# Hi products ahead of lo products in three steps of an eight-core attention and mixture-of-experts kernel

## The chip, the cores and the metric

One Trainium2 chip, all 8 cores, one launch. Every core runs the same program on its own share of the batch; the cores don't talk to each other. The metric is the device time of the slowest core in microseconds (us), as the median over several executions.

## What is computed

Four residual stages on x of shape 16 x 256 x 128, in float32. Each adds the layer norm of a branch to x:

```python
x = x + _layernorm(_L0_attn_ref(_layernorm(x), w_qkv, w_out, b_out))    # 16 heads of 64, softmax
x = x + _layernorm(_L0_ffn_ref(_layernorm(x), ...))    # shared + 8 experts of 256, gated by top 2
x = x + _layernorm(_L1_attn_ref(_layernorm(x), ...))   # linear attention with a decay, 16 heads of 8
x = x + _layernorm(_L1_ffn_ref(_layernorm(x), ...))    # shared + 16 experts of 64, gated by top 2
```

Each core has two of the 16 sequences (the two "streams", n = 0 and 1). All experts are computed for all tokens; a gate of zero drops what was not chosen.

## The kernel before

**Split products.** TensorE (PE) multiplies the large matrices in a float32 format of reduced precision. To keep the accuracy, an operand is split into a hi part (the rounded value) and a lo part (value minus hi), and one product becomes three matmuls that add up in PSUM: hi times hi, hi times lo, lo times hi (`product`, lines 147 to 152; every matmul has a weight load, PEld, of its own). The weights' parts are made once. An activation's parts are made in two steps for each tile: ScalarE (ACT) rounds the tile to the hi part, then VectorE (DVE) or GpSimd (POOL) subtracts hi from the tile. So lo always comes after hi.

**Steps and engines.** The order of the work of each engine is written out by hand as a list of steps; an engine runs its steps in this order and waits on semaphores for what others make. PSUM has 8 banks, and a table (HOMES, line 92) gives each result its bank; PE's helper `take` (line 416) waits until the bank's last user has been read. Three kinds of PE steps read an activation that has just been split:

- `scores(g)` (line 464), 16 times: scores of a pair of heads. hi is made by ACT's `qk_hi` (line 954), lo by DVE's `qk_lo` (line 1616). Twelve matmuls: for each half q of the queries, (hi, hi), (hi, lo), (lo, hi), each for two heads, which run as a pair on two halves of the rows.
- `project_out(g)` (line 508), 16 times: one `product` with the output weights. hi: ACT's `o_hi` (line 981); lo: DVE's `o_lo` (line 1629).
- `down(m)` (line 583), 28 times (18 in the first expert layer, 10 in the second): one or two products of the gated hidden tile (two in all but m = 18 and 23) with the down weights. hi: ACT's `h_hi` (line 1022); lo: POOL's `h_lo` (line 1345). For 8 steps late in the second layer (the table HALF_NO) POOL makes only the second half of lo, and DVE's `h_lo_half` (line 1813) the first half, with a semaphore of its own. The last step of a stream in the second layer has two bias matmuls ahead (line 596).

Each of these steps waits at its head for both parts. The steps are numbered, and `down(17)` is the last of the first expert layer, `down(26)` and `down(27)` the last two of the kernel. After the last `down` of a stream, ACT copies the sum to SBUF (`make_outT`, lines 991 and 995), PE transposes it back (line 523), and DVE takes the statistics of the layer norm (line 1490), from which POOL makes the inverse deviation (line 1306); in the last stage DVE then normalizes (`last_norm`, line 1557), adds (line 1567), and the result is stored.

Of the kernel before, what the change touches and what calls it, by code (L numbers as in the profile page):

```python
# [30 lines left out]
N = 256  # L31
# [4 lines left out]
PAIRS = HEADS // 2  # L36
# [5 lines left out]
STEPS = (2 * (E0 + 1), E1 // 2 + 1)  # L42
# [7 lines left out]
W_RING = 4  # L50
# [7 lines left out]
GROUPS = ([[s, s + 1] for s in range(0, STEPS[0], 2)], [[0]] + [[s, s + 1] for s in range(1, STEPS[1], 2)])  # L58
# [10 lines left out]
HALF_NO = {m: i for i, m in enumerate(m for m in MAPS if m > FIRST1 + 1)}  # L69
# [3 lines left out]
def last_group(layer, n):  # L73
    return M_NO[layer, n, len(GROUPS[layer]) - 1]
# [69 lines left out]
    return ap.bitcast(F32)  # L144


def product(pe, out, w, x, start=True, stop=True):

    (wh, wl), (xh, xl) = w, x
    pe.matmul(out, wh, xh, start=start, stop=False)  # L150
    pe.matmul(out, wh, xl, start=False, stop=False)  # L151
    return pe.matmul(out, wl, xh, start=False, stop=stop)  # L152


class Steps:
# [14 lines left out]
def build(nc, a, out):  # L170
    with ExitStack() as ctx:  # L171
        def sb(name, shape, dt=F32):
            return ctx.enter_context(nc.sbuf_tensor(name, shape, dt))

        def sem(name):
            return ctx.enter_context(nc.semaphore(name))

        def hi_lo(make, name, shape):
            return [make(f"{name}_{k}", shape, F32R) for k in ("hi", "lo")]


        x = sb("x", [P, STREAMS, TT, P])
# [11 lines left out]
        down_w = [hi_lo(sb, f"down{layer}", [P, STEPS[layer], P]) for layer in range(2)]  # L194
# [33 lines left out]
        with ExitStack() as late_ctx:  # L228
# [5 lines left out]
            h_w = [hi_lo(lsb, f"hw{i}", [P, 2 * N]) for i in range(W_RING)]  # L234
# [39 lines left out]
        qk_done, qk_hi_done, qk_lo_done = sem("qk_done"), sem("qk_hi_done"), sem("qk_lo_done")  # L274
# [3 lines left out]
        pv_done, o_hi_done, o_lo_done, proj_out_done = sem("pv_done"), sem("o_hi_done"), sem("o_lo_done"), sem("proj_out_done")  # L278
# [6 lines left out]
        map_done, h_done, h_hi_done, h_lo_done = sem("map_done"), sem("h_done"), sem("h_hi_done"), sem("h_lo_done")  # L285
# [5 lines left out]
        kv2_ready, h_lo_half_done = sem("kv2_ready"), sem("h_lo_half_done")  # L291
# [40 lines left out]
        def at(what, *key):  # L332
            return bank[home(what, *key)]
# [79 lines left out]
        def _(pe):  # L413
            held, waited = {}, {}

            def take(what, *key, until):


                b = home(what, *key)
                for release in held.get(b, ()):  # L420
                    pe.wait_ge(*release)
                held[b] = until
                return bank[b]

            def weights_ready(sem, count):
                if count > waited.get(sem.name, 0):
                    pe.wait_ge(sem, count)
                    waited[sem.name] = count

            def expert_weights(layer, i, s):  # L430

                if layer == 0:
                    weights_ready(chunk0_lo_done, 3 * (2 * i + s // 9) + s % 9 // 3 + 1)
                else:
                    weights_ready(chunk1_lo_done, 3 * i + s // 3 + 1)
# [15 lines left out]
            def project_qk(g):  # L451
                n, p = divmod(g, PAIRS)
                if p == 0:
                    yT_wait(0, n)
                if g in (0, PAIRS // 2):
                    pe.wait_ge(qkw_lo_done, 1 if g == 0 else 4)
                b = take("qk", g, until=[(qk_lo_done, g + 1)])
                rhs = [k[:, :] for k in yT[n]]
                product(pe, b[:, 0:N], [k[:, p, :] for k in wq], rhs)
                if g == 0:  # L460
                    pe.wait_ge(qkw_lo_done, 2)
                product(pe, b[:, N:], [k[:, p, :] for k in wk], rhs).then_inc(qk_done, 1)

            def scores(g):
                pe.wait_ge(qk_hi_done, g + 1)
                pe.wait_ge(qk_lo_done, g + 1)
                s = [take("score", 2 * g + head, until=[(exp_done, 2 * g + head + 1)]) for head in range(2)]
                hi, lo = qk[g % 2]
                for q in range(2):
                    for i, (wt, xt) in enumerate(((hi, hi), (hi, lo), (lo, hi))):  # L470
                        for head in range(2):
                            r = slice(DH * head, DH * head + DH)
                            ins = pe.matmul(s[head][:, q * N:(q + 1) * N], wt[r, q * P:(q + 1) * P],  # L473
                                            xt[r, N:], start=(i == 0), stop=(i == 2))
                ins.then_inc(s_done, 1)

            def project_v(n, v):
                half, t = divmod(v, 2)
                if v == 0:
                    yT_wait(0, n)  # L480
                    if n == 0:
                        pe.wait_ge(vow_lo_done, 1)
                b = take("v", n, v, until=[(v_read, 4 * n + v + 1)])
                cols = slice(half * INNER // 2, (half + 1) * INNER // 2)
                product(pe, b[:, :], [tile(v_, t) for v_ in yT[n]], [v_[:, cols] for v_ in wv]).then_inc(v_done, 1)
# [22 lines left out]
            def project_out(g):  # L508
                n, p = divmod(g, PAIRS)
                pe.wait_ge(o_hi_done, g + 1)  # L510
                pe.wait_ge(o_lo_done, g + 1)
                if g == 0:
                    pe.wait_ge(vow_lo_done, 2)
                if p == 0:
                    take("sum", n, until=[(outT_done, BACK_NO[1, n] + 1)])
                product(pe, at("sum", n)[:, 0:N], [k[:, p, :] for k in wo], [k[:, :] for k in o[g % 2]],
                        start=(p == 0), stop=(p == PAIRS - 1)).then_inc(proj_out_done, 1)

            def transpose_back(stage, n):
                pe.wait_ge(outT_done, BACK_NO[stage, n] + 1)  # L520
# [62 lines left out]
            def down(m):  # L583
                layer, n, j = MOE[m]
                pe.wait_ge(h_hi_done, m + 1)
                pe.wait_ge(h_lo_done, m + 1)
                if m in HALF_NO:
                    pe.wait_ge(h_lo_half_done, HALF_NO[m] + 1)
                if j == 0:
                    take("down", layer, n, until=[(outT_done, BACK_NO[(2, 4)[layer], n] + 1)])  # L590
                b = at("down", layer, n)[:, 0:N]
                if layer and m == last_group(layer, n):
                    weights_ready(small_lo_done, 4)
                    pe.wait_ge(gT_lo_ready, ROUTE[layer, n] + 1)
                    for v in be2_w:
                        pe.matmul(b, v[:, :], gT[n][:, :], start=False, stop=False)
                for i, s in enumerate(GROUPS[layer][j]):
                    expert_weights(layer, 2, s)
                    ins = product(pe, b, [v[:, s, :] for v in down_w[layer]],
                                  [v[:, i * N:(i + 1) * N] for v in h_w[m % W_RING]], start=(s == 0), stop=(s == STEPS[layer] - 1))  # L600
                ins.then_inc(down_done, 1)

            def lin_project(n, t):
# [51 lines left out]
            project_qk(0)  # L655
            project_qk(1)
            scores(0)
            scores(1)
            project_qk(2)
            project_v(0, 0)  # L660
            project_qk(3)
            project_v(0, 1)
            transpose_probs(0)
            scores(2)
            transpose_probs(1)
            scores(3)
# [16 lines left out]
            project_qk(7)  # L683
            transpose_probs(7)
            project_out(0)
            project_out(1)
            scores(6)
            transpose_probs(8)
            mix(2)
            mix(3)  # L690
            transpose_probs(9)
            project_qk(8)
            project_out(2)
            project_out(3)
            transpose_probs(10)
# [82 lines left out]
            up_b(4)  # L778
            up_b(5)
            down(0)  # L780
            gate_map(2)
            up_a(7)
            up_b(6)
            up_a(8)
            transpose_y(1, 1)
            up_b(7)
            down(1)
            up_a(9)
            gate_map(3)
            route(0, 1)  # L790
            gate_map(4)
            up_a(10)
            up_b(8)
            down(2)
            up_b(9)
            gate_map(5)
# [1525 lines left out]
```

## Time and profile before

| | us |
|---|---|
| median of 3 runs | 198.59 (198.13 to 198.6) |
| the profiled execution | 198.95 |
| span of its slowest core, 7 | 197.2 |
| spans of the eight cores | 193.7 to 197.2 |
| span of core 0 | 197.1 |

The span goes from the first to the last instruction of a core; 1.75 us of the profiled execution's time lie around it. All times in the rows are us from the start of the span, durations are us in the timeline and ns where marked. PE's matmuls are pipelined and the ends of their rows are modelled: what one costs is the distance from its start to the next one's start, not the duration in its row. In a timeline row, "x2" are several instructions merged, and the brackets give the idle time of the engine before it and who ended it.

### The profile page before, as it was taken

To read this page: it belongs to the slowest core of one execution; us is meant where nothing else is said; L and a number is where in the kernel's file an instruction comes from. 1 tells how busy PE (TensorE), PEld (TensorE's weight loads), DVE (VectorE), ACT (ScalarE), POOL (GpSimd) and SP (SyncE) were. 2 spreads that over 40 slices of the span, in tenths; PEclk is the share of its full clock that TensorE was granted. 3 is DMA by queue.
4 is the path that set the end of the run, shared out by engine and by line. 5 is a ranking of instruction groups with operands and counts; after the bars stand their busy time and mean duration, and the time that the engine had idled before them with its cause. 6 is when DMAs were issued, how large, how long until landed. Compare 5 with 4: busy or idle time off the path is not lost. (4 is left out here: it accounts for less than half of the span.)

```text
span 197.2 us, 4115 instructions; the slowest of 8 cores (193.7 to 197.2 us)
## 1 busy us (share of the span) xinstructions
PE 169.4 (86%) x1318; PEld 143.8 (73%) x1318; DVE 148.1 (75%) x444; ACT 132.4 (67%) x339; POOL 111.9 (57%) x148
## 2 busy tenths in 40 slices
PE   0179999999999998999999999997799998775970
PEld 0079877887786885897989999993594987674850
DVE  1278656568556967769998969988778688998973
ACT  2246899999999999999735674750130169984720
POOL 1043464749979996770437698767115145458641
PEclk9999999999999999999999999999999999999996
DMA  5882500300331230312000000000000000000001
GB/s 88 219 313 55 202 7 0 120 3 2 120 125 29 94 120 0 123 38 83 5 0 0 3 0 0 3 0 2 3 0 0 0 3 0 3 0 0 3 2 53
DMA packets 3701, 8.98 MB, mean 46 GB/s; under 512 B 352, under 2 KB 1504, under 8 KB 3680
## 3 DMA queue, kind: packets, MB, share of 16 engines
q1 hardware_dynamic: 3392, 8.39, 14.0%
q10 hardware_dynamic: 288, 0.33, 0.8%
q8 instruction: 11, 0.18, 0.4%
q14 instruction: 10, 0.08, 0.2%
HBM read 8.45 MB, written 0.26 MB: 44 GB/s over the span
## 5 line engine op out<-in xcount | busy, mean ns | idle before, releaser
L1345 POOL TENSOR_TENSOR hw_lo<-h,hw_hi 128x512 fp32r<-128x512 f32 (+1 forms) x28 | 31.4, 1140 | 17.9 <-ACT hw_hi L1022 17.2
L1312 POOL TENSOR_SCALAR probs<-probs,inv_sum 128x256 f32<-128x256 f32 x64 | 29.6, 476 | 12.0 <-DVE inv_sum L1625 11.9
L150 PE MATMUL bank<-yT_hi,up_hi 128*128 128x256 f32 x108 | 31.6, 293 | 0.8 <-DVE x L1530 0.4
L961 ACT ACTIVATE probs<-bank,neg_max 128x256 f32<-128x256 f32 x64 | 31.1, 536 | 1.7 <-DVE neg_max L1620 1.7
L152 PE MATMUL bank<-yT_hi,up_lo 128*128 128x256 f32 x108 | 30.2, 279 | 0.0
L151 PE MATMUL bank<-yT_lo,up_hi 128*128 128x256 f32 x108 | 30.2, 279 | 0.0
L1620 DVE TENSOR_REDUCE neg_max<-bank 128x2 f32<-128x512 f32 x32 | 21.3, 681 | 4.9 <-PE bank L473 4.9
L1022 ACT ACTIVATE hw_hi<-h 128x512 fp32r<-128x512 f32 (+1 forms) x28 | 17.0, 615 | 8.0 <-DVE h L1825 3.3
L150 PEld LDWEIGHTS bank<-yT_hi,up_hi 128*128 128x128 f32 x108 | 20.5, 189 | 1.5 <-DVE x L1530 0.6
L975 ACT ACTIVATE pT<-bank 128x512 f32<-128x512 f32 x32 | 20.2, 662 | 0.4 <-PE bank L492 0.4
L151 PEld LDWEIGHTS bank<-yT_lo,up_hi 128*128 128x128 f32 x108 | 20.4, 189 | 0.0
L152 PEld LDWEIGHTS bank<-yT_hi,up_lo 128*128 128x128 f32 x108 | 20.3, 188 | 0.0
L492 PE MATMUL bank<-const,probs 128*128 128x128 f32 x128 | 19.5, 278 | 0.0
L1825 DVE TENSOR_TENSOR h<-bank,h 128x512 f32<-128x512 f32 x24 | 16.2, 686 | 3.2 <-PE bank L576 2.5
L961 ACT ACTIVATION_READ_ACCUMULATOR probs<-bank,neg_max 128x1 f32 x64 | 17.2, 270 | 0.0
L504 PE MATMUL bank<-pT,values 128*64 128x256 f32 x128 | 16.9, 390 | 0.2 <-issue 0.2
L492 PEld LDWEIGHTS bank<-const,probs 128*128 128x128 f32 x128 | 14.3, 141 | 3.5 <-issue 1.9
L150 PE MATMUL bank<-hw_hi,down_hi 128*128 128x256 f32 x54 | 15.8, 292 | 0.7 <-DVE h L1805 0.3
L1008 ACT ACTIVATE silu<-bank 128x512 f32<-128x512 f32 x18 | 10.7, 594 | 6.8 <-DVE h L1801 5.2
L152 PE MATMUL bank<-hw_hi,down_lo 128*128 128x256 f32 x54 | 15.2, 282 | 0.0
L151 PE MATMUL bank<-hw_lo,down_hi 128*128 128x256 f32 x54 | 15.2, 281 | 0.0
L918 ACT ACTIVATE yT_hi<-bank 128x256 fp32r<-128x256 f32 x8 | 3.1, 390 | 17.0 <-PE bank L448 17.0
(207 smaller groups left out, 505.8 us busy)
## 6 DMA issues: line engine op xcount, KB each, us to landing
raw<-in_w SPq DMA_DIRECT2D x9, 576.0 KB, 3.8
raw<-in_w_qkv SPq DMA_DIRECT2D x3, 256.0 KB, 8.4
raw<-in_w_qkv SPq DMA_DIRECT2D x1, 512.0 KB, 8.5
raw<-in_w_out SPq DMA_DIRECT2D x1, 512.0 KB, 9.3
small<-in_small SPq DMA_DIRECT2D x1, 431.0 KB, 9.7
const<-in_const SPq DMA_DIRECT2D x1, 269.0 KB, 9.4
x<-in_x SPq DMA_DIRECT2D x2, 128.0 KB, 6.5
raw<-in_w_qkv ACTq DMA_DIRECT2D x1, 256.0 KB, 6.0
```

The source lines that it names most:

```text
L150: pe.matmul(out, wh, xh, start=start, stop=False)
L151: pe.matmul(out, wh, xl, start=False, stop=False)
L152: return pe.matmul(out, wl, xh, start=False, stop=stop)
L492: ins = pe.transpose(b[:, j * N + q * P:j * N + (q + 1) * P], probs[:, u % 4, q * N + j * P:q * N + (j + 1) * P], ident)
L504: ins = pe.matmul(b[DH * head:DH * head + DH, 0:N], v, pT[:, (2 * g + head) % 4, j * N:(j + 1) * N], start=(j == 0), stop=(j == 1))
L961: ins = act.activation(probs[:, u % 4, q * N:(q + 1) * N], at("score", u)[:, q * N:(q + 1) * N], ACT.Exp, bias=neg_max[:, u % 4, q:q + 1], ...
L975: act.activation(pT[:, u % 4, :], at("t", u)[:, :], ACT.Copy).then_inc(t_read, 1)
L1022: act.activation(h_w[m % W_RING][0][:, 0:w], h[m % H_RING][:, 0:w], ACT.Copy).then_inc(h_hi_done, 1)
L1312: ins = pool.tensor_scalar(v, v, inv_sum[:, u % 4, q:q + 1], 1.0, ALU.mult, ALU.mult)
L1345: pool.tensor_tensor(h_w[m % W_RING][1][:, cols], h[m % H_RING][:, cols], as32(h_w[m % W_RING][0][:, cols]), ALU.subtract)\
L1620: dve.tensor_reduce(neg_max[:, u % 4, :], at("score", u)[:, :].rearrange("p (q k) -> p q k", q=2), AX, ALU.max, negate=True).then_inc(max_ ...
L1825: dve.tensor_tensor(v, g, v, ALU.mult).then_inc(h_done, 1)
```

## The change

In `scores`, `project_out` and `down`, the wait for the lo part of the activation moves from the head of the step to the first matmul that reads it, and the matmuls that don't read it are put ahead of that one.

- `product` computes w_hi x_hi, w_lo x_hi, w_hi x_lo (before: w_hi x_hi, w_hi x_lo, w_lo x_hi), for all of its callers; a caller can hand it waits that go ahead of the third matmul, and `project_out` does so.
- `scores` keeps its order and waits for lo at its second pair of matmuls.
- `down` first does all matmuls with hi, of both products, then those with lo. In the 8 steps with a split lo, the first lo matmul waits for DVE's half and the second for POOL's.

```diff
-def product(pe, out, w, x, start=True, stop=True):
+def product(pe, out, w, x, start=True, stop=True, x_low=()):

     (wh, wl), (xh, xl) = w, x
     pe.matmul(out, wh, xh, start=start, stop=False)
-    pe.matmul(out, wh, xl, start=False, stop=False)
-    return pe.matmul(out, wl, xh, start=False, stop=stop)
+    pe.matmul(out, wl, xh, start=False, stop=False)
+    for wait in x_low:
+        pe.wait_ge(*wait)
+    return pe.matmul(out, wh, xl, start=False, stop=stop)
...
             def scores(g):
                 pe.wait_ge(qk_hi_done, g + 1)
-                pe.wait_ge(qk_lo_done, g + 1)
                 s = [take("score", 2 * g + head, until=[(exp_done, 2 * g + head + 1)]) for head in range(2)]
                 hi, lo = qk[g % 2]
                 for q in range(2):
                     for i, (wt, xt) in enumerate(((hi, hi), (hi, lo), (lo, hi))):
+                        if (q, i) == (0, 1):
+                            pe.wait_ge(qk_lo_done, g + 1)
...
             def project_out(g):
                 n, p = divmod(g, PAIRS)
                 pe.wait_ge(o_hi_done, g + 1)
-                pe.wait_ge(o_lo_done, g + 1)
...
-                        start=(p == 0), stop=(p == PAIRS - 1)).then_inc(proj_out_done, 1)
+                        start=(p == 0), stop=(p == PAIRS - 1), x_low=[(o_lo_done, g + 1)]).then_inc(proj_out_done, 1)
...
             def down(m):
                 layer, n, j = MOE[m]
                 pe.wait_ge(h_hi_done, m + 1)
-                pe.wait_ge(h_lo_done, m + 1)
-                if m in HALF_NO:
-                    pe.wait_ge(h_lo_half_done, HALF_NO[m] + 1)
...
+                hi, lo = h_w[m % W_RING]
                 for i, s in enumerate(GROUPS[layer][j]):
                     expert_weights(layer, 2, s)
-                    ins = product(pe, b, [v[:, s, :] for v in down_w[layer]],
-                                  [v[:, i * N:(i + 1) * N] for v in h_w[m % W_RING]], start=(s == 0), stop=(s == STEPS[layer] - 1))
+                    for w in down_w[layer]:
+                        pe.matmul(b, w[:, s, :], hi[:, i * N:(i + 1) * N], start=(s == 0 and w is down_w[layer][0]), stop=False)
+                if m in HALF_NO:
+                    pe.wait_ge(h_lo_half_done, HALF_NO[m] + 1)
+                else:
+                    pe.wait_ge(h_lo_done, m + 1)
+                for i, s in enumerate(GROUPS[layer][j]):
+                    if i and m in HALF_NO:
+                        pe.wait_ge(h_lo_done, m + 1)
+                    ins = pe.matmul(b, down_w[layer][0][:, s, :], lo[:, i * N:(i + 1) * N], start=False,
+                                    stop=(s == STEPS[layer] - 1))
                 ins.then_inc(down_done, 1)
```

## Rows read from the trace of the kernel before

**Rows 1.** The profile's page: busy us (share of the span) x instructions, by engine
```profile
PE 169.4 (86%) x1318; PEld 143.8 (73%) x1318; DVE 148.1 (75%) x444; ACT 132.4 (67%) x339; POOL 111.9 (57%) x148
```

**Rows 2.** Timeline at 41 us, DVE and PE: start, duration, engine, line
```profile
40.58 0.76 DVE L1629 TENSOR_TENSOR o_lo<-bank,o_hi 128x256 fp32r<-128x256 f32 x2 [0.36 <-ACT o_hi L981]
41.80 0.28 PE L152 MATMUL bank<-o_hi,wo_lo 128*128 128x256 f32 x1
41.92 0.28 PE L150 MATMUL bank<-o_hi,wo_hi 128*128 128x256 f32 x1
```

**Rows 3.** Timeline, the last two downs: PE, DVE, ACT
```profile
187.96 0.28 PE L152 MATMUL bank<-hw_hi,down_lo 128*128 128x256 f32 x1
188.35 0.35 PE L150 MATMUL bank<-hw_hi,down_hi 128*128 128x256 f32 x1
189.43 0.36 PE L596 MATMUL bank<-gT,be2w_hi 128*128 128x256 f32 x1
189.62 0.28 PE L596 MATMUL bank<-gT,be2w_lo 128*128 128x256 f32 x1
187.35 0.85 DVE L1813 TENSOR_TENSOR hw_lo<-h,hw_hi 128x256 fp32r<-128x256 f32 x1
188.53 0.65 DVE L1813 TENSOR_TENSOR hw_lo<-h,hw_hi 128x256 fp32r<-128x256 f32 x1
190.35 0.73 DVE L1557 TENSOR_SCALAR y<-bank,mean_var_branch,rstd_branch 128x128 f32<-128x128 f32 x2 [0.81 <-POOL rstd_branch L1306]
191.67 0.50 DVE L1490 BATCH_NORM_STATS2 stats<-bank 128x6 f32<-128x128 f32 x2 [0.59 <-PE bank L523]
187.45 0.63 ACT L1022 ACTIVATE hw_hi<-h 128x512 fp32r<-128x512 f32 x1 [0.35 <-DVE h L1825]
190.67 0.47 ACT L995 ACTIVATE outT<-bank,small 128x256 f32<-128x256 f32 x1 [2.58 <-PE bank L152]
```

**Rows 4.** Timeline, the last down of the first expert layer
```profile
130.09 2.54 POOL L1345 TENSOR_TENSOR hw_lo<-h,hw_hi 128x512 fp32r<-128x512 f32 x2 [1.36 <-ACT hw_hi L1022]
132.41 0.28 PE L152 MATMUL bank<-hw_hi,down_lo 128*128 128x256 f32 x1
132.78 0.36 PE L150 MATMUL bank<-hw_hi,down_hi 128*128 128x256 f32 x1
133.89 0.69 DVE L1877 TENSOR_TENSOR kv<-kw,qkvr 128x512 f32<-128x512 f32 x1
134.67 0.49 DVE L1490 BATCH_NORM_STATS2 stats<-bank 128x6 f32<-128x128 f32 x2
```

**Rows 5.** Timeline, the first scores: core 7; the last row is core 0's
```profile
13.12 0.66 DVE L1616 TENSOR_TENSOR qk_lo<-bank,qk_hi 128x512 fp32r<-128x512 f32 x1
13.93 0.58 PE L473 MATMUL bank<-qk_hi 64*128 64x256 f32 x2 [0.70 <-ACT qk_hi L954]
14.28 0.45 PE L473 MATMUL bank<-qk_lo,qk_hi 64*128 64x256 f32 x2
15.61 1.29 DVE L1620 TENSOR_REDUCE neg_max<-bank 128x2 f32<-128x512 f32 x2 [0.43 <-PE bank L473]
15.58 0.69 DVE L1620 TENSOR_REDUCE neg_max<-bank 128x2 f32<-128x512 f32 x1
```

**Rows 6.** Timeline, the last scores
```profile
77.81 0.68 DVE L1616 TENSOR_TENSOR qk_lo<-bank,qk_hi 128x512 fp32r<-128x512 f32 x1
78.73 0.39 PE L473 MATMUL bank<-qk_hi 64*128 64x256 f32 x2 [0.38 <-DVE qk_lo L1616]
80.33 0.60 ACT L975 ACTIVATE pT<-bank 128x512 f32<-128x512 f32 x1 [0.37 <-PE bank L492]
```

**Rows 7.** One more stop of PE; busy time in two stretches (PE PEld DVE ACT POOL, clock, DMA)
```profile
63.10 0.39 PE L473 MATMUL bank<-qk_hi 64*128 64x256 f32 x2 [0.17 <-issue]
23.14:70.10 46.96, 46.64 (x412) 37.02 (x411) 32.26 (x85) 46.96 (x144) 34.97 (x58) 1.00 0.18 54
91.79:103.90 12.11, 11.63 (x99) 11.26 (x98) 11.44 (x32) 6.80 (x13) 4.08 (x4) 1.00 0.01 2
```

## The prediction

> **What bounds the kernel now.** I read the page first. TensorE (PE) shows 86% of the span busy, more than any other engine [rows 1], but the ends of its rows are modelled, so I take the distance between starts: 0.12 us for a matmul of 256 columns (41.80 to 41.92, [rows 2]). No engine is the bound everywhere. From 23 to 70 us ScalarE (ACT) is busy 46.96 of 46.96 us; from 91.8 to 103.9 VectorE (DVE) is busy 11.44 of 12.11 us [rows 7]; the end is a chain through all of them. So the change is worth something only where PE stops for a lo part and somebody on the path then waits for PE. I went through the timeline step by step, 16 scores, 16 project_outs and 28 downs, and compared the end of the lo part's maker with the start at which PE's stream would have reached the step.
>
> PE stops for lo in seven steps: scores 0, 12 and 15, project_out 15, down 17, 26 and 27. In the other 53 the lo part is there before PE is. What a wait costs that is already met is in [rows 2]: the two lo parts end by 41.34, and project_out(3), which waits for hi and lo at its head, starts at 41.92, 0.12 after the matmul ahead of it. So a met wait costs nothing in the stream.
>
> **The tail, down(26) and down(27)** [rows 3]. PE could start down(26) at 187.96 + 0.12 = 188.08; it starts at 188.35, because DVE's half of lo ends at 187.35 + 0.85 = 188.20. Down(27) starts at 189.43, because DVE's half ends at 188.53 + 0.65 = 189.18. The first matmul after such a stop also takes 0.19 (189.43 to 189.62) in place of 0.12, a restart of 0.07. So down(27) is through at 189.43 + 0.07 + 8 x 0.12 = 190.46 (two bias matmuls and six of the two products), and ACT's copy starts at 190.67.
>
> After the change down(26) starts at 188.08 with four hi matmuls (to 188.56; lo is there at 188.20) and is through with six at 188.80. Down(27)'s hi part ends at 187.45 + 0.63 = 188.08. Its bias and hi matmuls run to 188.80 + 6 x 0.12 = 189.52, lo is there at 189.18, and it is through at 189.76. PE gains 190.46 - 189.76 = 0.70 us, and ACT's copy and PE's transpose with it. DVE's statistics (191.67) waited for that transpose with DVE idle for 0.59 [rows 3]. What is late next is DVE itself: its normalization of stream 0 ends at 190.35 + 0.73 = 191.08 and hangs on GpSimd (POOL), not on PE. So the statistics start at 191.08 and the gain is **0.59 us**. All that follows, to the last store, is one chain behind these statistics. Bounds: 0.56 if both restarts come back inside the steps (0.70 - 2 x 0.07), 0.70 if DVE's work gets earlier as well. I take 0.59, since the cap is read directly.
>
> **Down(17)** [rows 4]. POOL's lo ends at 130.09 + 2.54 = 132.63; PE would start at 132.41 + 0.12 = 132.53 and starts at 132.78. With the four hi matmuls ahead, stop and restart go: 0.25 + 0.07 = 0.32 for PE. Behind it come a copy, a transpose and DVE's statistics at 134.67, but DVE is in its outer product until 133.89 + 0.69 = 134.58. So **0.09 us**, between 0 and 0.32.
>
> **Scores(0)** [rows 5]. lo ends at 13.12 + 0.66 = 13.78 and PE starts at 13.93 (the bracket names the ACT instruction nearest in time; the hi part that this step needs is older). Only the first pair of matmuls reads no lo, so one pair moves ahead: at most the 0.35 to the next pair (13.93 to 14.28). On core 7 DVE then waits for PE (0.43 idle before 15.61), so it counts; on core 0 the same DVE instruction starts at 15.58 straight behind another, with no idle time, so nothing is gained there. Core 0's span is only 0.1 us shorter, so what core 7 gains here beyond that shows little in the slowest core. I take **0.10 us**, between 0 and 0.35.
>
> **Scores(15)** [rows 6]. PE stops for lo (77.81 + 0.68 = 78.49, start at 78.73) and ACT waits for PE (0.37 idle before 80.33). But in the bank table the first head's scores (score 30) lie in bank 1, where qk 15 lies too, so `take` still waits at the head until DVE has read that bank, which is the same lo part. The stop stays. The table has this in 11 of the 16 steps (2 to 5, 7 to 9, 11, 13 to 15). What goes is one of two waits for the same thing: the start comes 0.24 after lo here and 0.15 after lo in scores(0), where no bank is waited for. I take the difference, **0.09 us**, between 0 and 0.09.
>
> **Nothing** for scores(12), which stops PE at 63.10 but lies where ACT has no idle time [rows 7], and for project_out(15), in the stretch where DVE is busy; if that cover were gone, each would give about a pair or two matmuls, 0.12 to 0.24. Nothing for the new order in `product` for its other callers, the up products and projections: the same three matmuls with a weight load each, and the lo weights were waited for ahead of them before. No transfer moves, and SyncE's and POOL's queues are untouched. Behind the moved wait stand the rest of the step and all later PE steps, as behind the old one; PE keeps its order, so it commits to nothing sooner that it could have done instead.
>
> **Sum**: 0.59 + 0.09 + 0.10 + 0.09 = 0.87 us. Of the profiled execution that is 198.95 - 0.87 = 198.08; the median of the runs lies 0.36 below that execution, so I predict 198.59 - 0.87 = **197.7 us**, 0.4% faster. A measurement of this kernel can tell about 0.3%, 0.6 us, from no change, so the sum is not far above what can be told.
>
> **Rivals.**
>
> *Smaller than it can be told.* The tail alone, at its lower bound, and nothing elsewhere: 198.59 - 0.56 = 198.0; with part of the tail taken by another late wait of DVE or POOL, 198.2. For it: each of the three small terms has 0 as one end, and DVE already caps two of the four. Against: the tail's stop stands in the timelines of all eight cores. Chance 0.33.
>
> *Slower: the wait inside the step breaks PE's stream.* Place: ahead of the first lo matmul of every down, with a second wait in the 8 steps with a split lo, 28 + 8 = 36 waits; those in the attention are covered by ACT. Price: if every such wait costs the restart of 0.07 that [rows 3] show after a stop, 36 x 0.07 = 2.5 us, and 198.59 + 2.5 - 0.87 = 200.2. It decides above 0.87 / 36 = 0.024 us per wait. For it: no row shows a wait for a lo part between the matmuls of a down. Against: [rows 2], a met wait at 0.12. The Trainium skill, "TensorE: Matmul & The Clock Gate", Part 2, says that PE's queue pulls weight loads ahead of matmuls in flight while the matmuls keep their order; by that rule a wait inside a step holds back the weight load behind it, which would be this rival with its 200.2. The trace bears it out only for waits that are not met. Chance 0.10.
>
> **How the numbers follow.** The forecast, faster by more than 0.3%, has 0.57, the first rival (within 0.3%) 0.33, the second (slower) 0.10. The low end takes every upper bound, 0.70 + 0.32 + 0.35 + 0.09 = 1.46, that is 197.1, and 0.2 for the scatter of the runs: 196.9. The high end holds the first rival with the same scatter: 198.8. The second rival's 200.2 is left out.
>
> **What would show it.** In the changed trace: down(26) and down(27) without a stop of PE, the copy of the last stage about 0.7 earlier against its own stream-0 normalization, and DVE's last statistics straight behind that normalization, not idle. In down(17) no stop, and DVE's statistics after it straight behind the outer product. In scores(15) the stop as before. In scores(0) one pair, a stop, then the rest. Distances of 0.12 across the moved waits. It would be wrong if matmuls behind the moved waits started 0.19 after the one ahead, or if DVE's last statistics kept their idle time.

## The result and the profile after

The changed kernel takes 197.47 us (median of 7 runs, 196.89 to 197.94) against 198.6 (198.13 to 199.2) measured beside it: a ratio of 0.9933 with a 95% interval of 0.9914 to 0.9951, 1.0 to 1.7 us less. Predicted were 197.7 us and a gain of 0.87.

The slowest core's time scatters by some 0.7 us from run to run, so I use two finer measures. One is the mean over the eight cores' spans: 195.55 us over 84 runs of the kernel before, 194.28 over 7 of the changed one, **-1.27 +- 0.21** (twice the standard error). Runs in which the chip granted its cores a lower clock and they took some 8% longer or more, 4 of 88 of the kernel before, are left out of every number. The other measure is three distances between two starts in the profile of one core, each over one of the places that the prediction named. They agree to 0.04 us over the eight cores of a run, but for the third in some kernels and one core of the run f5:

- **S1**, around scores(15): from DVE's qk_lo(14) to ACT's first copy of the transposed probabilities (pT) behind scores(15). Before 7.06 to 7.07, after **6.61**.
- **S2**, behind down(17): from DVE's last outer product to the statistics. Before 0.78, after **0.61**.
- **S3**, the tail: from DVE's stream-0 normalization to the last statistics. Before 1.31 in the median core (1.30 to 1.41), after **0.65**.

Together they have shrunk by 0.46 + 0.17 + 0.66 = 1.29, which is the 1.27 within its error. Not all of S2 lasts: from stream 0's statistics ahead of down(17) to those of the linear attention (118.77 to 148.34 on core 7 before) it takes 29.55 before and 29.43 after in the mean of the cores, so 0.12 of the 0.17 stays, and the sum is 1.24. So the three places account for the gain; what else there may be is within the error of 0.21.

The line of the engines from the profile's page, of the slowest core, here 0 (compare [rows 1], core 7): the work is the same.

```profile
PE 168.1 (86%) x1318; PEld 143.7 (74%) x1318; DVE 147.3 (75%) x444; ACT 131.7 (67%) x339; POOL 112.3 (57%) x148
```

**The tail**, core 7 (its rows before are [rows 3]). Timeline of the changed kernel: start, duration, engine, line.

```profile
186.26 0.40 PE L608 MATMUL bank<-hw_lo,down_hi 128*128 128x256 f32 x2
186.50 0.28 PE L600 MATMUL bank<-hw_hi,down_hi 128*128 128x256 f32 x1
186.97 0.40 PE L608 MATMUL bank<-hw_lo,down_hi 128*128 128x256 f32 x2
187.21 0.28 PE L595 MATMUL bank<-gT,be2w_hi 128*128 128x256 f32 x1
...
185.78 0.86 DVE L1822 TENSOR_TENSOR hw_lo<-h,hw_hi 128x256 fp32r<-128x256 f32 x1
186.97 0.65 DVE L1822 TENSOR_TENSOR hw_lo<-h,hw_hi 128x256 fp32r<-128x256 f32 x1
...
188.36 0.48 ACT L1004 ACTIVATE outT<-bank,small 128x256 f32<-128x256 f32 x1 [1.84 <-PE bank L608]
188.79 0.73 DVE L1566 TENSOR_SCALAR y<-bank,mean_var_branch,rstd_branch 128x128 f32<-128x128 f32 x2 [0.81 <-POOL rstd_branch L1315]
189.44 0.48 DVE L1499 BATCH_NORM_STATS2 stats<-bank 128x6 f32<-128x128 f32 x2
```

Down(26) starts at 186.50, 0.12 behind the last matmul of down(25) (two merged, 186.26 and 186.38), and down(27) at 187.21 as closely behind down(26). There is no stop. The lo halves still end late (185.78 + 0.86 = 186.64, after down(26) has started, and 186.97 + 0.65 = 187.62, after down(27) has), but the hi matmuls cover them. ACT's copy stands 0.43 ahead of the normalization (188.36 against 188.79), where it stood 0.32 behind it, so PE's part of the path is 0.75 earlier. The statistics have lost their idle time: they stand 0.65 behind the normalization, which itself waits for POOL as before.

**Down(17)**, core 7 ([rows 4] before), timeline of the changed kernel.

```profile
128.91 1.29 POOL L1354 TENSOR_TENSOR hw_lo<-h,hw_hi 128x512 fp32r<-128x512 f32 x1
130.10 0.28 PE L600 MATMUL bank<-hw_hi,down_hi 128*128 128x256 f32 x1
130.57 0.40 PE L608 MATMUL bank<-hw_lo,down_hi 128*128 128x256 f32 x2
131.44 0.69 DVE L1886 TENSOR_TENSOR kv<-kw,qkvr 128x512 f32<-128x512 f32 x1
132.05 0.29 DVE L1499 BATCH_NORM_STATS2 stats<-bank 128x6 f32<-128x128 f32 x1
```

POOL's lo ends at 128.91 + 1.29 = 130.20, after the step has started (130.10) and before its first lo matmul (130.57). The statistics follow the outer product directly, at 0.61.

**Around scores(15)** is where the prediction missed. First the kernel before, core 7, rows that were not shown. `proj_lo` is the lo part of the linear attention's projection weights, made by DVE; `down_lo` is that of the down weights, made by POOL in pieces. POOL's row is for 75.5 us on, its second and third piece merged; the second alone takes 1.00.

```profile
73.27 0.69 DVE L1616 TENSOR_TENSOR qk_lo<-bank,qk_hi 128x512 fp32r<-128x512 f32 x1 [0.38 <-ACT qk_hi L954]
74.31 0.39 PE L473 MATMUL bank<-qk_hi 64*128 64x256 f32 x2
75.33 0.69 DVE L1620 TENSOR_REDUCE neg_max<-bank 128x2 f32<-128x512 f32 x1 [1.04 <-PE bank L473]
75.83 2.31 POOL L1330 TENSOR_TENSOR down_lo<-raw,down_hi 128x384 fp32r<-128x384 f32 x2
75.94 1.34 DVE L1606 TENSOR_TENSOR proj_lo<-proj,proj_hi 128x416 fp32r<-128x416 f32 x1
77.20 0.68 DVE L1620 TENSOR_REDUCE neg_max<-bank 128x2 f32<-128x512 f32 x1
```

And the changed kernel, core 7.

```profile
71.25 0.69 DVE L1625 TENSOR_TENSOR qk_lo<-bank,qk_hi 128x512 fp32r<-128x512 f32 x1 [0.41 <-ACT qk_hi L963]
72.05 0.39 PE L476 MATMUL bank<-qk_hi 64*128 64x256 f32 x2
73.08 0.69 DVE L1629 TENSOR_REDUCE neg_max<-bank 128x2 f32<-128x512 f32 x1 [0.80 <-PE bank L476]
73.68 0.61 DVE L1615 TENSOR_TENSOR proj_lo<-proj,proj_hi 128x416 fp32r<-128x416 f32 x1
73.81 1.35 POOL L1339 TENSOR_TENSOR down_lo<-raw,down_hi 128x384 fp32r<-128x384 f32 x1
74.22 0.68 DVE L1629 TENSOR_REDUCE neg_max<-bank 128x2 f32<-128x512 f32 x1
74.82 0.68 DVE L1625 TENSOR_TENSOR qk_lo<-bank,qk_hi 128x512 fp32r<-128x512 f32 x1
76.26 0.39 PE L476 MATMUL bank<-qk_hi 64*128 64x256 f32 x2
77.86 0.60 ACT L984 ACTIVATE pT<-bank 128x512 f32<-128x512 f32 x1
```

`proj_lo` is a DVE subtraction that the change does not touch. Before, it started at 75.94, 0.11 behind a POOL piece (75.83), and the next DVE instruction started 1.26 later, 0.37 behind the end of that piece (76.83). After, it starts at 73.68, 0.13 ahead of that piece (73.81), and takes 0.54; now it is POOL's row that is long, 1.35. What put it ahead is PE: scores(14) starts 1.04 behind qk_lo(14) before (74.31 - 73.27) and 0.80 after, and DVE's reduction waits for that step. The saved 0.72 brings the lo part of scores(15) forward: it ends at 75.50, and scores(15) starts at 76.26 with no idle time of PE put down to lo, where [rows 6] had 0.38.

### The profile page after: what moved, and what is told of

Read it like the earlier page. It is cut to its first block and busy times, and to the rows that moved or that the text cites. A ratio compares the mean times of both kernels' runs of the same rounds, so it can differ in the third digit from the quotient of the medians.

```text
span 195.3 us, 4061 instructions; the slowest of 8 cores (192.1 to 195.3 us)
## 1 busy us (share of the span) xinstructions
PE 168.1 (86%) x1318; PEld 143.7 (74%) x1318; DVE 147.3 (75%) x444; ACT 131.7 (67%) x339; POOL 112.3 (57%) x148
## 5 line engine op out<-in xcount | busy, mean ns | idle before, releaser
L970 ACT ACTIVATE probs<-bank,neg_max 128x256 f32<-128x256 f32 x64 | 32.3, 592 | 0.9 <-DVE neg_max L1629 0.9
L984 ACT ACTIVATE pT<-bank 128x512 f32<-128x512 f32 x32 | 21.3, 715 | 0.0
L970 ACT ACTIVATION_READ_ACCUMULATOR probs<-bank,neg_max 128x1 f32 x64 | 20.7, 327 | 0.0
L600 PE MATMUL bank<-hw_hi,down_hi 128*128 128x256 f32 x54 | 15.1, 299 | 0.3 <-DVE h L1814 0.2
L600 PE MATMUL bank<-hw_hi,down_lo 128*128 128x256 f32 x54 | 14.7, 291 | 0.0
L1339 POOL TENSOR_TENSOR up_lo<-raw,up_hi 128x384 fp32r<-128x384 f32 x12 | 12.1, 1020 | 3.7 <-ACT up_hi L943 3.7
```

The lines of the kernel that those rows point to most:

```text
L600: pe.matmul(b, w[:, s, :], hi[:, i * N:(i + 1) * N], start=(s == 0 and w is down_w[layer][0]), stop=False)
L970: ins = act.activation(probs[:, u % 4, q * N:(q + 1) * N], at("score", u)[:, q * N:(q + 1) * N], ACT.Exp, bias=neg_max[:, u % 4, q:q + 1], ...
L984: act.activation(pT[:, u % 4, :], at("t", u)[:, :], ACT.Copy).then_inc(t_read, 1)
```

## The experiments

My first theory was that the gain has two sources: `down` (S2 and S3), and a lead that PE wins in scores(12) and DVE turns into an earlier `proj_lo` (S1). All runs in one table; "span" is the change of the mean over the eight cores' spans (+- twice its standard error) against the kernel before measured beside the run, for the whole change and f7 against all 84 of its runs; S1 to S3 are medians over the eight cores.

| run | ratio to before (95%) | span | S1 | S2 | S3 |
|---|---|---|---|---|---|
| before | 1 | 0 | 7.07 | 0.78 | 1.31 |
| the whole change | 0.9933 (0.9914 to 0.9951) | -1.27 +- 0.21 | 6.61 | 0.61 | 0.65 |
| e1_down_only | 0.9978 (0.9959 to 0.9997) | -0.73 +- 0.22 | 7.07 | 0.61 | 0.65 |
| e2_scores12_only | 1.0005 (0.9986 to 1.0024) | -0.05 +- 0.14 | 7.06 | 0.78 | 1.31 |
| e3_all_but_scores12 | 0.9959 (0.9942 to 0.9976) | -0.92 +- 0.12 | 6.92 | 0.61 | 0.65 |
| e4_proj_lo_later | 0.9994 (0.9971 to 1.0017) | -0.39 +- 0.12 | 6.61 | 0.79 | 1.32 |
| e5_order_only | 1.0005 (0.9986 to 1.0023) | +0.02 +- 0.16 | 7.07 | 0.79 | 1.32 |
| e6_more_waits | 0.9951 (0.9927 to 0.9974) | -1.19 +- 0.18 | 6.61 | 0.61 | 0.65 |
| e7_all_but_down | 0.9986 (0.9964 to 1.0008) | -0.58 +- 0.22 | 6.61 | 0.79 | 1.31 |
| e8_piece_in_halves | 1.0032 (1.0006 to 1.0058) | -0.42 +- 0.31 | 6.65 | 0.79 | 1.31 |
| f1_no_half26 | 0.9931 (0.9903 to 0.9959) | -1.38 +- 0.16 | 6.61 | 0.61 | 0.84 |
| f5_halves_prod | 0.9774 (0.9759 to 0.9789) | -4.04 +- 0.16 | 6.61 | 0.61 | 0.65 |
| f6_halves_prod_lo | 0.9803 (0.9783 to 0.9823) | -3.81 +- 0.15 | 6.61 | 1.19 | 0.64 |
| f7_halves_alone | 0.9887 (0.9864 to 0.9909) | -2.44 +- 0.28 | 7.07 | 0.79 | 1.49 |

**e1: the change in `down` alone.** The edit is the part of the diff in `down`, and nothing else.

> Only down has the new order and the later waits; scores, project_out and product are as in the kernel before. Theory (the gain has two places: 0.67 in the tail and 0.12 behind down(17), both from down, and 0.45 around scores(15), which comes from scores): 0.8 us faster than before, DVE's last statistics 0.65 after the start of its stream-0 normalization (1.32 before), but DVE's proj_lo still 1.26 from its start to the next start, and PE's stop ahead of scores(15) as before. Rival (all of it comes from down): 1.2 to 1.3 us faster, as the whole change.

S2 and S3 have their new values, S1 its old one, and the mean span is 0.73 shorter (expected 0.8). The theory holds; `down` is worth what S2 and S3 show, not the whole.

**e2: one wait moved, in scores(12).**

```diff
-                pe.wait_ge(qk_lo_done, g + 1)
+                if g != 12:
+                    pe.wait_ge(qk_lo_done, g + 1)
...
+                        if g == 12 and (q, i) == (0, 1):
+                            pe.wait_ge(qk_lo_done, g + 1)
```

> The kernel before, with the wait for lo moved in one step, scores(12). Theory (PE's lead of 0.18 from scores(12) lets DVE's proj_lo start ahead of POOL's down_lo piece instead of behind it, so that the lo part of scores(15) is early): 0.45 us faster, proj_lo 0.50 from its start to the next start instead of 1.26, no stop of PE for lo ahead of scores(15). Rival (the prediction's: scores(12) is covered by ACT): same time, proj_lo 1.26, the stop as before.

My theory fell in this form: no gain. The trace shows how near it was (e2, core 7).

```profile
73.49 1.02 POOL L1333 TENSOR_TENSOR down_lo<-raw,down_hi 128x384 fp32r<-128x384 f32 x1
73.55 1.40 DVE L1609 TENSOR_TENSOR proj_lo<-proj,proj_hi 128x416 fp32r<-128x416 f32 x1
```

`proj_lo` starts 0.06 behind the POOL piece instead of 0.11 (0.01 to 0.08 over the eight cores, before 0.08 to 0.15), still behind, and waits even longer.

**e3: all of the change but scores(12).** In the changed kernel, scores(12) waits for lo at its head again and not at its second pair.

> The whole change, but scores(12) waits for lo at its head as in the kernel before. Theory (lead from scores(12), then the order of DVE and POOL): the 0.45 us is lost again, 0.8 us faster than before, proj_lo back at 1.26. Rival (the moved wait in scores(15) itself frees PE there): 1.2 to 1.3 us faster, as the whole change, without a stop ahead of scores(15).

```profile
72.63 1.01 POOL L1341 TENSOR_TENSOR down_lo<-raw,down_hi 128x384 fp32r<-128x384 f32 x1
72.64 1.45 DVE L1617 TENSOR_TENSOR proj_lo<-proj,proj_hi 128x416 fp32r<-128x416 f32 x1
```

Again behind, on this core (7) by 0.01, and in all eight. S1 is 6.92: the waits moved there are worth 0.15. PE starts scores(15) 0.10 behind the end of lo in every core, with 0.22 to 0.24 idle, where the kernel before starts it 0.25 behind with 0.38 to 0.40 idle; so the stop is shorter by 0.15, but it stays. The other 0.31 of S1 need `proj_lo` ahead of the piece. So scores(12)'s lead is necessary (e3) and not sufficient (e2); together with the other waits moved in the attention it carries `proj_lo` across.

**e7: all but `down`**, to see that this sum is enough without `down`.

> The change in scores, project_out and product; down as in the kernel before. Theory (the lead from scores(12) alone was too small, that of all scores together is enough for proj_lo to start ahead of POOL's piece): 0.45 us faster than before, proj_lo 0.50 from start to next start in all cores, down(17) and the tail as before. Rival (the flip of DVE and POOL needs something from down too, or is chance): 0.1 to 0.15 us faster, proj_lo at 1.26 to 1.35 in most cores.

S1 is 6.61 in all eight cores, and `proj_lo` takes 0.50 to 0.53. The mean span shrinks by 0.58 +- 0.22, with S1 alone 0.46. The ratio's interval reaches 1, so by time alone this run would prove nothing.

**e4: no wait moved, `proj_lo` out of POOL's way.** This asks whether a late `proj_lo` alone makes the stretch long.

```diff
-            split_proj()
             maxima(29)
             qk_lo(15)
             o_lo(11)
+            split_proj()
```

> The kernel before with no wait moved; DVE's proj_lo stands three steps later in DVE's list, behind o_lo(11), where POOL has nothing to do. Theory (DVE waited behind POOL's piece inside proj_lo, and the lo part of scores(15) with it): 0.4 us faster, the lo part of scores(15) some 1.2 us earlier against ACT, PE's stop ahead of scores(15) gone, proj_lo 0.50 to 0.6. Rival (the long proj_lo costs nothing, the gain around scores(15) is the moved waits'): same time.

```profile
75.50 0.69 DVE L1616 TENSOR_TENSOR qk_lo<-bank,qk_hi 128x512 fp32r<-128x512 f32 x1
77.01 0.58 DVE L1606 TENSOR_TENSOR proj_lo<-proj,proj_hi 128x416 fp32r<-128x416 f32 x1
77.06 0.39 PE L473 MATMUL bank<-qk_hi 64*128 64x256 f32 x2
```

In this run (core 7) lo of scores(15) ends at 76.19 and PE starts the step at 77.06, without a stop for lo and with all waits at its head. S1 is 6.61, the value of the whole change. The mean span agrees (-0.39); the slowest core's ratio cannot tell it. `proj_lo` takes 0.50 to the next start where POOL has nothing to do. But the edit takes all of it, and not only its wait, from ahead of the lo part of scores(15), so it shows that an early lo part is worth the whole 0.46 without a moved wait; that `proj_lo` is late because of POOL is for the next run to show.

**e8: no wait moved, the POOL piece in two halves.** This asks what DVE waits for: the instruction in flight, or POOL being busy.

```diff
-                pool.tensor_tensor(lo[:, cols], chunk_raw(j)[:, cols], as32(hi[:, cols]), ALU.subtract).then_inc(chunk0_lo_done, 1)
+                half = [cols] if k != 13 else [slice(r * PIECE + i, r * PIECE + i + PIECE // 2) for i in (0, PIECE // 2)]
+                for cols in half:
+                    ins = pool.tensor_tensor(lo[:, cols], chunk_raw(j)[:, cols], as32(hi[:, cols]), ALU.subtract)
+                ins.then_inc(chunk0_lo_done, 1)
```

> The kernel before with no wait moved; only the one POOL piece of down_lo behind which DVE's proj_lo waited is made in two instructions of half the width. Theory (DVE waits until the POOL instruction in flight ends): proj_lo 0.85 to 0.95 from start to next start instead of 1.26, the lo part of scores(15) 0.35 earlier against ACT, 0.3 to 0.4 us less in the stretch around scores(15). Rival (proj_lo is slow while POOL is busy at all, however its work is cut): 1.26 as before, nothing gained.

```profile
72.64 0.89 DVE L1609 TENSOR_TENSOR proj_lo<-proj,proj_hi 128x416 fp32r<-128x416 f32 x1
73.05 0.93 POOL L1332 TENSOR_TENSOR down_lo<-raw,down_hi 128x192 fp32r<-128x192 f32 x1
73.46 0.68 DVE L1623 TENSOR_REDUCE neg_max<-bank 128x2 f32<-128x512 f32 x1
```

0.82 from start to next start on this core (0.82 to 0.90 over the eight) in place of 1.26: DVE now waits for the first half only and goes ahead of the second, whose row is then long (0.93). S1 falls to 6.65. The time of the slowest core did not follow, 1.0032 times before with an interval above 1, while the mean span is 0.42 shorter. Single cores were long (197.5 to 198.2 in four of the six runs), and the profiled execution is one of the other two. In it TensorE's mean granted clock from 170 to 192 us, a mix of its two levels (1.2 and 2.4 GHz), lies between 0.88 and 0.96 of the higher one depending on the core; from 20 to 170 us it was 1.00, and in this stretch PE is busy for only 14 to 16 of the 22 us. It is past the place edited, and in the kernel before the same stretch shows 0.90 to 1.00. Whether that makes the long cores, and whether it has to do with the edit, was not tried and stays open.

**e5: the new order, with all waits at the head.** Seen from the changed kernel:

```diff
                 pe.wait_ge(h_hi_done, m + 1)
+                pe.wait_ge(h_lo_done, m + 1)
+                if m in HALF_NO:
+                    pe.wait_ge(h_lo_half_done, HALF_NO[m] + 1)
```

and likewise in `scores` and `project_out`.

> The new order of the matmuls in product and in down, but every wait for lo at the head of its step, as before. Theory (the gain is the moved wait, the order alone is worth nothing): same time as before within 0.3%, DVE's last statistics 1.32 after the start of its stream-0 normalization, proj_lo still 1.26 from start to next start. Rival (order alone gives part of it): 0.3 to 0.6 us faster, with one of these two places shorter.

Nothing: +0.02, and S1 to S3 as before. The order only makes the moved wait useful.

**e6: the price of a wait inside a step.** In the changed kernel, `pe.wait_ge(h_hi_done, m + 1)` ahead of each matmul of a product in `down`.

> The whole change, and ahead of every one of the 162 product matmuls of down one more wait for the hi part, which is met already. Theory (a met wait between matmuls costs nothing): same as the whole change within 0.3%, distances of 0.12 us between the matmuls of a down that follow each other. Rival (the prediction's slower case, 0.07 per wait): distances of 0.19, and 162 x 0.07 = 11.3 us more PE time, of which the stretch of the first expert layer, where PE is 90% busy and more, shows several us.

```profile
112.23 0.28 PE L601 MATMUL bank<-hw_hi,down_hi 128*128 128x256 f32 x1
112.35 0.28 PE L601 MATMUL bank<-hw_hi,down_lo 128*128 128x256 f32 x1
112.47 0.28 PE L601 MATMUL bank<-hw_hi,down_hi 128*128 128x256 f32 x1
```

Each of these matmuls has its own wait, and the distance is still 0.12 (core 7). Of the 1152 distances between two matmuls of `down` in the eight cores, 67 are 0.19 to 0.21, in the changed kernel 62. The span is that of the whole change within the error. So the price of a met wait between matmuls is nothing here.

**f1: the next cap in the tail.** After the change the statistics wait for DVE. In f1, on top of the change, POOL makes all of the lo part of down(26).

```diff
-HALF_NO = {m: i for i, m in enumerate(m for m in MAPS if m > FIRST1 + 1)}
+HALF_NO = {m: i for i, m in enumerate(m for m in MAPS if m > FIRST1 + 1 and m not in (26,))}
...
-            h_lo_half(26)
```

> The whole change, and POOL makes all of the lo part of down(26), so that DVE's half, which takes 0.86 beside POOL's, falls away. Theory (after the change the last statistics wait for DVE, 0.65 behind its stream-0 normalization, while PE's transposes are done 0.2 earlier, and PE no longer needs lo of down(26) early): 0.2 us faster than the whole change, DVE's last statistics at PE's transposes. Rival (POOL's whole lo of 1.27 is late for PE or for the inverse deviation that follows on POOL): 0.1 to 0.4 us slower than the whole change.

Neither: -1.38 +- 0.16 is the whole change's -1.27 within the errors. Counted from DVE's last product of the hidden tile, the normalization comes 0.17 earlier (3.44 in place of 3.61 in the median core), but PE starts down(27) 0.09 later (2.12 and 2.03), so its transposes come later too, and the statistics, which now wait for them, stand at 4.28 in place of 4.26. So S3 rises to 0.84, and nothing is gained.

**f5, f6, f7: DVE's other waits behind POOL.** Once one knows how such a wait looks, the routing of the second expert layer is full of them. The changed kernel, core 7:

```profile
170.43 0.55 DVE L1788 TENSOR_SCALAR four<-four 128x8 f32<-128x8 f32 x1
171.60 1.29 POOL L1354 TENSOR_TENSOR hw_lo<-h,hw_hi 128x512 fp32r<-128x512 f32 x1
171.66 1.28 DVE L1794 TENSOR_TENSOR logit<-logit,four 128x32 f32<-128x32 f32 x1
175.08 1.27 POOL L1361 TENSOR_TENSOR h<-b_part,silu 128x512 f32<-128x512 f32 x1 [2.19 <-ACT b_part L1039]
175.12 1.27 DVE L1695 TENSOR_TENSOR hit<-hit 128x32 f32<-128x32 f32 x1
176.48 1.27 DVE L1712 TENSOR_TENSOR gate_b<-hit,probs_e 128x32 f32<-128x32 f32 x2
```

`logit` and `hit`, of 32 columns, take as long as POOL's instructions of 512, because they start 0.06 and 0.04 behind one and end with it. f5 cuts POOL's product in two (f6 also its lo parts, f7 is f5's edit on the kernel before):

```diff
-                pool.tensor_tensor(h[m % H_RING][:, 0:w], b_part[m % 2][:, 0:w], silu[m % 2][:, 0:w], ALU.mult)\
-                    .then_inc(pool_prod_done, 1)
+                for at in range(0, w, N):
+                    ins = pool.tensor_tensor(h[m % H_RING][:, at:at + N], b_part[m % 2][:, at:at + N],
+                                             silu[m % 2][:, at:at + N], ALU.mult)
+                ins.then_inc(pool_prod_done, 1)
```

> The whole change, and POOL's product of the gated hidden tiles in the second expert layer (1.27 us each) in two halves. Theory (DVE's short routing instructions wait there behind a whole POOL instruction, some 0.8 to 1.1 us each at four places, and DVE is on the path): 0.3 to 1.0 us faster than the whole change, the rows of DVE at these places (0.94, 1.01, 0.54 and 1.26) at most 0.75. Rival (DVE's waits there are covered by PE): same as the whole change, POOL 0.1 later per halved product.

```profile
170.88 0.50 DVE L1790 TENSOR_SCALAR four<-four 128x8 f32<-128x8 f32 x1
171.91 0.19 DVE L1796 TENSOR_TENSOR logit<-logit,four 128x32 f32<-128x32 f32 x1
172.01 1.29 POOL L1354 TENSOR_TENSOR hw_lo<-h,hw_hi 128x512 fp32r<-128x512 f32 x1
174.43 0.19 DVE L1697 TENSOR_TENSOR hit<-hit 128x32 f32<-128x32 f32 x1
174.70 0.29 DVE L1714 TENSOR_TENSOR gate_b<-hit,probs_e 128x32 f32<-128x32 f32 x2
174.92 1.43 POOL L1362 TENSOR_TENSOR h<-b_part,silu 128x256 f32<-128x256 f32 x2 [1.62 <-ACT b_part L1039]
```

The direction was right and the size far off. From the start of `four` to the end of `gate_b` it takes 174.99 - 170.88 = 4.11 us in place of 177.75 - 170.43 = 7.32. Not because the waits are halved, as I had expected: the three are gone (0.19, 0.19, 0.29), as `logit` now starts 0.10 ahead of POOL's piece, and `hit` and `gate_b` before its next product. The 32-column rows are as short on all eight cores. f5 takes 194.27 us, 3.2 below the changed kernel (2.8 in the mean span), and is the fastest of all.

> As the run with halved products, and POOL's lo parts of the gated tiles in halves too, in both expert layers. Theory: DVE's waits behind them (0.86 and 1.44 ahead of the linear attention, 1.27 in the second layer) shrink to half, 0.2 to 0.6 us faster than with halved products alone. Rival (POOL's halves cost 0.1 each and lo comes later for PE): 0.1 to 0.5 slower than with halved products alone.

The rival: 194.75 us, no better than f5. Down(17) in f6, core 7:

```profile
127.40 2.99 POOL L1356 TENSOR_TENSOR hw_lo<-h,hw_hi 128x256 fp32r<-128x256 f32 x4 [0.98 <-ACT hw_hi L1031]
130.44 0.30 PEld L608 LDWEIGHTS bank<-hw_lo,down_hi 128*128 128x128 f32 x2 [0.17 <-POOL hw_lo L1356]
131.90 0.49 DVE L1504 BATCH_NORM_STATS2 stats<-bank 128x6 f32<-128x128 f32 x2 [0.50 <-PE bank L525]
```

S2 rises from 0.61 to 1.19 for two reasons. DVE reaches its outer product 0.41 earlier (mean of the cores, counted from the statistics of stream 0), and then sits idle for 0.50 until PE's transposes are done; so what DVE waited for POOL there was covered by PE. And the statistics come 0.17 later than in f5, as before the change: POOL's four halves take 2.99 where two whole parts took 2.53, so lo is late again and PE stops for it inside the step. What down(17) had gained is lost.

> The kernel before, no wait moved, with only POOL's products of the second expert layer in halves. Theory (the 3.0 us in DVE's routing between 170 and 178 us come from DVE's waits behind POOL alone and add to the moved waits' 1.3): 3.0 us faster than before, DVE's last statistics 1.32 after the start of its stream-0 normalization and proj_lo at 1.26, as before. Rival (the moved waits are needed for it): 1.5 us or less.

2.44 +- 0.28 less span without any moved wait, S1 as before; the 3.0 expected was too much. -2.44 - 1.27 = -3.71, f5 has -4.04: the two add up, within the errors. They need not add up exactly: in f7 S3 is 1.49 to 1.50 in five of the eight cores, so in its tail there is more for the moved waits to gain than in the kernel before.

## Why the prediction was right, and where it was wrong

**The tail: right, under-sized.** No stop of PE in any core, 0.75 gained by PE's path on core 7 (0.70 forecast), and the next thing late is DVE's own normalization, as forecast. The term was 0.59, it measured 0.66. I had read the cap from the end of DVE's row (0.73 for the pair), but the next DVE instruction starts 0.65 after the first of the pair.

**Down(17): right, under-sized** in the same way: 0.09 forecast from a row of 0.69, 0.17 measured, as the next instruction starts 0.61 behind. That 0.05 of it is lost again in the next stage was not foreseen.

**Scores(0): nothing seen.** The shape was as forecast, one pair of matmuls ahead of lo and the rest behind it: on core 7 lo ends at 13.05 and PE starts pairs at 12.90 and 13.28. But who waits for it? Before, DVE's first reduction had idle time in front of it in only two of the eight cores (0.43 and 0.07); in the changed profile it stands directly behind another DVE instruction in all eight, and the three stretches leave nothing of the 1.27 for it that the error lets one see. The 0.10 was inside its bounds of 0 to 0.35.

**Scores(15) with scores(12): the step that failed.** Forecast were "The stop stays" and 0.09, and nothing for scores(12) because ACT has no idle time. Measured: the stop is gone and S1 is 0.46 shorter. Of this, 0.15 come with the moved waits alone (e3). There the stop stays, as I had argued from the bank table, but PE starts 0.10 behind lo and not 0.15, the value that I had borrowed from scores(0); so 0.15 is over the upper bound of 0.09. The other 0.31 come from a place that I did not look at: PE's lead reaches DVE, not ACT, and lets one DVE subtraction start ahead of a POOL instruction instead of behind it. I asked of every step who waits for PE, but not whether the waiter, coming earlier, meets another engine in a different order. Shown: e4 and e8 give a stretch of 6.61 and 6.65 with no wait moved, and e2 and e3 that neither part of the lead is enough alone. The two parts are not two separate gains: with `proj_lo` early, e4 has the whole 0.46 without the 0.15.

**The slower rival: its price is nothing** (e6). Its count was also wrong, as 7 steps have a split lo and not 8, 35 waits and not 36. The rule of the Trainium skill weighed there, in "TensorE: Matmul & The Clock Gate", Part 2, would have given a price only if a met wait held back the weight load behind it, and e6 shows none.

**The sum**: 0.87 forecast; 1.27 measured as the mean span, 1.13 as the difference of the medians. By the three stretches (1.29), 0.42 were missing: 0.37 at scores(15) and 0.15 at the two DVE caps, less the 0.10 for scores(0). That the total fell so near is partly luck: a quarter of the gain came by a mechanism that the forecast did not have; without it, in e3, the mean span is shorter by 0.92.

## What to carry to other kernels

Reading the operand that comes late last, with its wait at that place, cost nothing on TensorE here and is worth what the next engine leaves of it; so work out the next cap, start to start. Then ask of each engine that will come earlier whether it shares anything with one that will not: here a lead of 0.2 us decided over 0.7 us of another engine. Where VectorE rows start inside a GpSimd row and end with it, cut the GpSimd instruction or move one of the two; in f5 and f7 that was worth more than the change itself.

## What the runs showed of the hardware

DVE's `proj_lo` and POOL's piece take turns, and the order of starts decides. Twelve profiled kernels keep `proj_lo` and the POOL piece as they are, 96 cores. In 49, DVE starts 0.01 to 0.15 us behind the piece, and the next DVE instruction comes after 1.23 to 1.37 us; in 47 it starts 0.01 to 0.14 ahead, and it is 0.50 to 0.55. No core is between. Even in f5, whose edit lies 90 us later, one core (5) fell on the other side by 0.01. DVE's waiting shows as a longer row and not as idle time. The Trainium skill, "SBUF — State Buffer", section "SBUF: two separate sides", says that the two engines share a port pair as an exclusive lock: a VectorE instruction with two inputs in SBUF and a GpSimd instruction that reads SBUF exclude each other, and whichever starts first holds the pair for the whole instruction. The trace agrees, with the numbers above and with e8, where the wait ends with the half in flight.

Not every DVE instruction waits. `neg_max` and `qk_lo`, of 512 columns, read a PSUM bank; where such a row lies wholly inside a POOL row (92 in the changed kernel) it takes 0.67 to 0.69 us, and beside no POOL row (38) 0.68 to 0.69.

162 waits that were already met, one ahead of each matmul of `down`, left the matmul distance at 0.12 us (e6).
